# Order of the lh and hl convolutions, the filter tiles and the placing of the values

**Trace summary.** How to read it: one execution, slowest core, us unless ns; L and a number is a source line. 1 busy time by engine, 2 the same in 40 slices (tenths; PEclk the granted TensorE clock), 3 DMA queues, 4 the chain that set the end, 5 groups by cost and what they waited for, 6 DMA issues and landing times.

```text
span 602.3 us, 26234 instructions
## 1 busy us (share of the span) xinstructions
PE 473.0 (79%) x12018; PEld 264.3 (44%) x12018; DVE 440.5 (73%) x598; ACT 328.1 (54%) x478; POOL 128.3 (21%) x168
## 2 busy tenths in 40 slices
PE   0142678699879995999689987999598959998960
PEld 0041254355435562545445644555254625564520
DVE  4855185699778979599759976997887975853672
ACT  1690457438754686357733884468546672472320
POOL 2573003500360017000620045001700062000000
PEclk9999969799969996799859996999799986999885
DMA  7005600371636342642456063714355236014006
GB/s 155 4 1 122 166 3 3 89 182 21 138 69 157 70 109 67 152 106 47 99 126 163 5 139 76 178 41 110 70 141 115 64 81 146 3 40 108 3 1 139
DMA packets 27197, 52.89 MB, mean 88 GB/s; under 512 B 8432, under 2 KB 12752, under 8 KB 27088
## 3 DMA queue, kind: packets, MB, share of 16 engines
q1 hardware_dynamic: 26752, 51.03, 37.0%
q10 hardware_dynamic: 336, 0.19, 0.2%
HBM read 17.08 MB, written 16.78 MB: 56 GB/s over the span
## 4 chain that ended last, share of the span: by engine, by line
PE 40%; DVE 25%; SPq 11%; ACT 8%; issue 7%; DMA 4%; POOL 4%; DVEq 0%; ACTq 0%
PE scores L1039 9%; PE scores L1011 8%; SPq L415 6%; PE bank L1011 5%; PE scores L1031 5%; DVE bn L688 5%; PE group L1054 5%; SPq L428 5%; DMA x_all<-in_x 4%; POOL staged L348 4%; PE group L1060 4%; DVE values L900 3%; DVE x_all L877 3%; DVE lows L737 3%; DVE sums L733 2%
## 5 line engine op out<-in xcount | busy, mean ns | idle before, releaser
L1011 PE MATMUL scores<-stack,w_conv 64*32 64x512 f16 x4608 | 133.9, 380 | 2.5 <-DMA stack<-staged 1.4
L599 ACT ACTIVATE probs<-scores,t_unit 128x1024 f32<-128x1024 f32 x64 | 71.2, 1112 | 110.2 <-PE scores L1039 110.2
L348 POOL TENSOR_TENSOR staged<-low_low,staged 128x256 f16<-128x256 f32 x32 | 26.2, 819 | 353.6 <-ACT staged L516 353.5
L1011 PEld LDWEIGHTS scores<-stack,w_conv 64*32 64x32 f16 x4608 | 66.0, 92 | 74.4 <-issue 20.1
L911 DVE RECIPROCAL inv_sum<-group 128x256 f32<-128x256 f32 x32 | 56.0, 1750 | 43.8 <-PE group L1060 43.6
L1039 PE MATMUL scores<-quer,q_unit 32*64 32x256 f32 x1024 | 84.7, 453 | 0.0
L1011 PE MATMUL bank<-stack,w_conv 64*32 64x512 f16 (+1 forms) x2736 | 71.8, 355 | 2.0 <-issue 2.0
L1031 PE MATMUL scores<-bias_parts,flip_h 128*128 128x512 f16 x128 | 47.0, 455 | 27.9 <-DVE values L900 27.9
L1011 PEld LDWEIGHTS bank<-stack,w_conv 64*32 64x32 f16 x2736 | 60.1, 94 | 12.1 <-issue 4.5
L1039 PEld LDWEIGHTS scores<-quer,q_unit 32*64 32x64 f32 x1024 | 37.8, 155 | 47.8 <-issue 41.9
L348 POOL TENSOR_TENSOR staged<-sums,staged 128x256 f16<-128x256 f32 x64 | 53.8, 860 | 0.0
(11 more groups left out here) (128 smaller groups left out, 647.0 us busy)
## 6 DMA issues: line engine op xcount, KB each, us to landing
x_all<-in_x SPq DMA_DIRECT2D x128, 128.0 KB, 3.4
out<-x_all SPq DMA_DIRECT2D x128, 128.0 KB, 2.5
stack<-staged SPq DMA_DIRECT2D x96, 132.0 KB, 2.4
stack<-staged SPq DMA_DIRECT2D x32, 99.0 KB, 2.3
stack<-staged SPq DMA_DIRECT2D x32, 33.0 KB, 1.9
highs<-in_L_conv_rel_bias_table SPq DMA_DIRECT2D x8, 8.0 KB
probs<-in_L_conv_w_highout ACTq DMA_DIRECT2D x3, 36.0 KB, 4.1
probs<-in_L_conv_w_high ACTq DMA_DIRECT2D x2, 36.0 KB, 3.1
```

Source lines behind the costliest of these rows:

```text
L348: last = pool.tensor_tensor(low[:, band], whole, high[:, band], ALU.subtract)
L599: nc.scalar.activation(probs[:, u % 2], scores[u % 2][:, :, :, :], ACT.Exp, scale=t_unit[:, :]).then_inc(exped, 1)
L1011: last = nc.tensor.matmul(bank[BANK_OF[name]][C * t:C * t + C, at:at + HW * rows], w_conv[2 * C * half:2 * C * half + 2 * C, split, pair, ...
```

**Timings so far.**

| | before |
|---|---|
| median of 3 runs | 602.12 us (601.61 to 604.02) |
| profiled execution, its own time | 604.4 us |
| its span in the trace | 602.3 us |
| TensorE busy (matmul) | 473.0 us, 79% |
| VectorE busy | 440.5 us, 73% |
| ScalarE busy | 328.1 us, 54% |
| GpSimd busy | 128.3 us, 21% |
| mean granted TensorE clock | 0.902 of full speed |
| chain that ended last: PE / DVE / SP queue / ACT | 40% / 25% / 11% / 8% |
| exponential of one unit (L599), mean | 1112 ns |

**Reference program.**

```
ll, lh, hl, hh = dwt_haar(gn(x))                          # each 32 x 64 x 64
filt = relu(conv1x1(relu(conv3x3(cat(lh, hl), groups=2))))
v_in = depthwise3x3(conv1x1(ll))                          # only the value third is needed
v    = v_in * filt + v_in
q    = windows of 8 x 8 of roll(ll), normalised over the 8 channels of a head (4 heads)
attn = softmax((q q^T + bias) * temperature)              # 64 x 64 per window and head
out  = conv1x1(roll back(attn v))
lh2, hl2, hh2 = relu(conv3x3(cat(lh, hl, hh), groups=3))
y    = x + idwt_haar(out, lh2, hl2, hh2)
```

**Change tried.** The pair `lh_0`/`hl_0` moves behind `hidden(1)`, and `lh_1`/`hl_1` behind the second filter tile. ScalarE evicts `filt_1` ahead of `lh_1`. VectorE gates the first half of the values ahead of its third Haar chunk, evicts `lh_0` and `hl_0` behind it, and places the first tile of values ahead of its fourth Haar chunk. The second tile of values is placed by ScalarE, which then takes two exponentials before its fourth normalised chunk. TensorE waits for each placed tile only at the unit that first reads it. The stores of the previous image wait for tiles in the new order.

```diff
 BANK_OF = {... "v_1": 0, "hh_1": 1, "var": 7,
-           "lh_0": 2, "hl_0": 3, "filt_0": 6, "h1_2": 4, "h1_3": 5, "lh_1": 0, "hl_1": 1, "filt_1": 7, ...}
+           "filt_0": 6, "h1_2": 4, "h1_3": 5, "lh_0": 2, "hl_0": 3, "filt_1": 7, "lh_1": 0, "hl_1": 1, ...}
@@ sync, store_spread
-                        wait_tile(sp, during, ("hh_1", "hl_0", "h1_3", "hl_1")[q])
+                        wait_tile(sp, during, ("hh_1", "h1_3", "hl_0", "hl_1")[q])
@@ scalar
+            def place_values(img, j):
+                name = f"vt_{j}"
+                b = BANK_OF[name]
+                need(act, weighted, UNITS * img.i)
+                wait_tile(act, img, name)
+                for w in range(2):
+                    for s in range(2):
+                        last = nc.scalar.activation(*placing(j, w, s), ACT.Copy)
+                last.then_inc(evicted[b], 1)
@@ scalar, step_image
                 hidden(3)
                 if nxt is not None:
                     norm_chunk(nxt, 1)
+                filt(1)
                 need(act, merge_step, 4 * img.i)
                 high(0, 1)
-                filt(1)
                 if nxt is not None:
                     norm_chunk(nxt, 2)
+                place_values(img, 1)
+                exp_unit(img, 0)
+                exp_unit(img, 1)
+                if nxt is not None:
                     norm_chunk(nxt, 3)
-                for u in range(UNITS):
+                for u in range(2, UNITS):
                     exp_unit(img, u)
@@ vector, step_image
                     channel_affine(nxt)
+                gate_values(img, 0)
+                if nxt is not None:
+                    dwt(nxt, range(2, 3))
                 take_high(img, 0, 0)
                 take_high(img, 1, 0)
-                gate_values(img, 0)
-                if nxt is not None:
-                    dwt(nxt, range(2, 3))
                 gate_values(img, 1)
                 take_high(img, 1, 1)
+                place_values(img, 0)
                 if nxt is not None:
                     dwt(nxt, range(3, CH))
-                place_values(img, 0)
-                place_values(img, 1)
@@ tensor, step_image
-                high(0)
                 filt(0)
                 hidden(1)
+                high(0)
+                filt(1)
                 high(1)
-                filt(1)
                 pe.wait_ge(gated, 2 * img.i + 2)
                 ...
                 score(img, 0)
-                for name in ("h1_2", "h1_3", "vt_0", "vt_1"):
+                for name in ("h1_2", "h1_3"):
                     wait_evicted(pe, img, name)
                 for u in range(UNITS):
                     if u + 1 < UNITS:
                         score(img, u + 1)
+                    if u in (0, 2):
+                        wait_evicted(pe, img, f"vt_{u // 2}")
                     weigh(img, u)
```

More of the change, by code:

```diff
@@ L68 @@
 BANK_OF = {"ss_0": 0, "ss_1": 1, "v_0": 2, "hh_0": 3, "proj_0": 6, "proj_1": 7, "h1_0": 4, "h1_1": 5, "mean": 6,
-           "v_1": 0, "hh_1": 1, "var": 7, "lh_0": 2, "hl_0": 3, "filt_0": 6, "h1_2": 4, "h1_3": 5, "lh_1": 0, "hl_1": 1,
-           "filt_1": 7, "vt_0": 6, "vt_1": 7}
+           "v_1": 0, "hh_1": 1, "var": 7, "filt_0": 6, "h1_2": 4, "h1_3": 5, "lh_0": 2, "hl_0": 3, "filt_1": 7, "lh_1": 0,
+           "hl_1": 1, "vt_0": 6, "vt_1": 7}
 TILES = list(BANK_OF)
@@ L324, in taps, with placing @@
             return stack[2 * C * half:2 * C * half + 2 * C, slot, at:at + rows * PITCH].rearrange("p (r c) -> p r c", c=PITCH)[:, :, 0:HW]
+        def placing(j, w, s):
+            src = bank[BANK_OF[f"vt_{j}"]][N * w:N * w + N, :].rearrange("p (a s h d) -> p a s h d", s=2, h=HEADS, d=HD)
+            dst = values[N * w:N * w + N, HC * j:HC * j + HC].rearrange("p w (a s) h e -> p (w a) s h e", s=2)
+            at = 2 * HD * s + HD * w
+            return dst[:, :, s, :, at:at + HD], src[:, :, s, :, :]
         block = ctx.enter_context(nc.Block())
@@ L895, in place_values @@
                     for s in range(2):
[L896 to L900, removed]
+                        last = nc.vector.tensor_copy(*placing(j, w, s))
                 last.then_inc(evicted[b], 1)
@@ L937, in step_image @@
                     channel_affine(nxt)
-                take_high(img, 0, 0)
-                take_high(img, 1, 0)
                 gate_values(img, 0)
@@ L942, in step_image @@
                     dwt(nxt, range(2, 3))
+                take_high(img, 0, 0)
+                take_high(img, 1, 0)
                 gate_values(img, 1)
                 take_high(img, 1, 1)
+                place_values(img, 0)
                 if nxt is not None:
                     dwt(nxt, range(3, CH))
-                place_values(img, 0)
-                place_values(img, 1)
                 for g in range(GROUPS):
```

**Predicted.** The prediction took the loop from fills to fills (64.0 us) to bind after the change: 15 to 32 us lost over seven images, 3 to 5 us given back in the last, about 18 us in sum; 619 us, range 598 to 636.

**After the run.** New time over old: 1.0072, so slower.

The changed kernel takes 608.75 us (median of 20 executions) beside 603.93 us for the kernel before in the same session. The ratio is 1.0072, 95% interval 1.0049 to 1.0095: slower by 0.7%, where 619 us had been forecast, with a range from 598 to 636 us. The range holds it; the slowdown forecast was more than three times the one measured. The ratios in this document are taken over fast executions alone, so they are not exactly the quotient of the two medians printed with them.

A forecast was written before the change was run, and what follows sets the result against it.

The forecast's parts named there:

- Which loop binds: Of TensorE's loop and the 64.0 us loop of fills, loads, statistics and chunks, the second was expected to bind after the change.
- Why the chunk is late: VectorE's evictions and placed tile, and ScalarE's placed tile and two exponentials, make the fourth staged chunk end 3.2 to 5.6 us later.
- The slack: In the loop through the fills, about 1 us comes off the chunk's lateness, leaving 2.2 to 4.6 us in each of seven images.
- The step that failed: The last image, with no next one to prepare, gives back 3 to 5 us.
- the loop's term: The later fills, loads and statistics cost 2.2 to 4.6 us in each of seven images, 15 to 32 us.
- the 3 to 8 us an image that TensorE gains: On TensorE, shorter waits for placed and gated values, and perhaps a clock that stays up longer, save 3 to 8 us an image.
- The strongest way to the other side: Fills' loop has more slack, late chunk hides behind attention units, TensorE keeps about 3 us an image: near 578 us; faster 0.19.

**Why the prediction was right on the loop and wrong on the end.**

The cause of the outcome: the change makes the fourth normalised chunk of the next image late, and with it a chain of DMAs that hands itself from image to image, by 2.55 us an image on average, 17.8 us over seven images. TensorE, which the change did speed up, gives back 13.8 us, and only once, at the end. 17.8 - 13.8 is the 4.0 us between the spans (602.3 and 606.3 us). The forecast had the first of these terms 4 us too large and the second about 10 us too small.

- **Which loop binds.** The prediction held that two loops run side by side, TensorE's and the one of 20 fills, 16 loads, statistics, Haar chunks and normalised chunks, 64.0 us long, and that the second would bind after the change. It does: fills start every 66.64 us on average, against 64.09. With 3.4 us more of TensorE's work in each image (5.42 us for two sums where 1.98 us stood) the changed kernel stayed at 66.60 us and got 0.7% slower; the kernel before, with the same work, went to 66.87 us and got 4.4% slower. So the change exchanged two nearly tied loops for one that binds and an engine with room. The loads lie in this loop although they need nothing of the chunk: SyncE issues them in program order behind the fills. By the program they also wait for scores of the image before; in the kernel before four of them did so, 3.7 us in all, after the change none. The Trainium skill, DMA: Bandwidth & Descriptors, section "Anatomy of one DMA — SWDGE (gpsimd) path", says that a wait on a semaphore happens on the sequencer that issues, ahead of dispatch, and not on the DMA engines; by that rule all that stands behind a waiting fill waits with it, and the trace agrees for SyncE's queue: the fourth chunk, ready at 177.83 us, releases the fills at 177.91 us, and the 16 loads begin at 192.68 us, 0.10 us behind the end of the fills' 14.67 us.

- **Why the chunk is late.** The prediction put it 3.2 to 5.6 us later: on VectorE two evictions and a placed tile now stand ahead of the fourth Haar chunk, on ScalarE two exponentials ahead of the normalised chunk. Measured it is 2.5 us on average over seven images, under the low end: 3.4 to 3.7 us in the four images in which the chunk had come at its earliest before, about 2 us in two others, and nothing in image 2. The two scores ahead of the second exponential were short, as TensorE's clock was up: both together took 3.1 us (304.32 to 307.39), with 1.09 us for the products of one where 1.98 us stood before. Both orders count. With the fourth Haar chunk put back ahead of the placed tile, and the fourth normalised chunk ahead of the two exponentials, the loop fell to 64.41 us and the ratio from 1.0072 to 0.9938. With VectorE's order alone put back the chunk came 1.1 us earlier in most images, the loop fell by 0.3 us (66.30), the ratio was 0.9964 and the exponentials ended last. With ScalarE's order alone put back nothing was gained on the loop (66.83 us), since VectorE ended last, and the ratio was 1.0134 (1.0057 to 1.0210): TensorE then waited 46.1 us for exponentials instead of 8.2, and the span was 6.7 us over that of the changed kernel.

- **The slack.** The prediction took about 1 us of slack off the lateness of the chunk in each image, which left 2.2 to 4.6 us. On average nothing came off: the chunk was 2.5 us later and the loop 2.55 us longer. The forecast of 15 to 32 us for seven images holds the 17.8 us, but by luck: a lateness put too high and a slack that wasn't there partly cancelled, and without the slack the same terms give 22 to 39 us. The sum is loose as well: the middle of that term is 23.8 us, less 4 us for the end 19.8 us, where the prediction wrote about 18; and 602.12 + 18 is 620 us, where it wrote 619.

- **The step that failed.** The prediction let the last image, which has no next one to prepare, give back 3 to 5 us. The end gave back 13.8 us. That is about 10 of the 14 us by which the forecast sum of 18 us missed the 4.0 us between the spans; the other 4 us are the loop's term, 17.8 us where 22 us went into the sum. Of the 13.8 us, 5.2 us are the last image's own work, with its waits for gated and placed values (1.51 and 1.56 us) gone and its clock up; that alone is what the prediction thought of. The other 8.6 us are TensorE's lag. Before the change it reached the last convolutions 26.68 us after the fills had started, afterwards 18.06 us. The lag was there because TensorE finished the attention of one image late; the loop of fills hid what TensorE gained in every other image, and behind the last fills there is no further turn to hide it. The prediction had the 3 to 8 us an image that TensorE gains, and no part of them entered its sum; the loop hides them in each image but the last, and at the end they show. The gain itself was rightly sized: from the waits that went (27.9 and 8.5 us), those that came (6.5 us for exponentials, 7.8 us for the hidden tiles) and the 18.5 us less of busy time, an estimate is 5 us an image.

- **The strongest way to the other side.** It said that the fills' loop might have more slack, that the late chunk hides behind the attention units, and that the time then is near 578 us. The late chunk hid nowhere: the loop grew by as much as the chunk was late. The TensorE half of the change, put alone on the kernel before (tiles placed by two engines, waited for only where they are read), gave 594.88 us beside 603.73, ratio 0.9823: a real gain, small because the loop stayed at 64.01 us and because 22.0 us of waits for exponentials took the place of 27.9 us of waits for placed values.

- **Reading by the busiest engine.** The Trainium skill, Perfetto Trace Analysis, section "Identifying the Most-Contended Engine", advises to improve the engine with the highest occupancy first, and to judge TensorE's headroom by its arithmetic (MFU) or by the busy share of its weight loads, not by its matmul share. By weight loads TensorE is at 44% of the span before the change and by matmuls at 79%; VectorE is at 73%. Here the rule does not point to the gain: TensorE's matmul time fell by 18.5 us and VectorE's busy time by 7.9 us, and the kernel got slower, as no engine's occupancy shows the loop of transfers between images.

Two things stay open. With VectorE's order alone undone the trace shows 2.2 us of the roughly 6 us that the ratios give (4.4 us by the medians). And the kernel before with the placing split alone was expected to shed 8.6 us of lag and shed 4.5 us; the waits for exponentials are the likely reason, but no run took them away alone.

**What to carry to other kernels.**

In a kernel that pipelines over images, look for loops that pass from one iteration to the next (here fills, loads, statistics, chunks, fills), measure each by the distance of the same event in successive iterations, and count every reordering against each loop. Work moved ahead of the item that starts a transfer costs time in each iteration, as far as no other way to that item is longer, while a gain on an engine that isn't in the binding loop shows only once, at the end; size that end by the distance from the last transfer to the work that reads it. Where two engines feed the same item, undo both orders together as well: here that took 2.2 us off the loop, while VectorE's order alone took off 0.3 us and ScalarE's nothing. Where work moves from one engine to another, look for the wait that comes back under the new engine's name.

**What the runs showed of the hardware.**

ScalarE placed a tile of values out of PSUM in four copies of 64 partitions by 256 in 1.29 us, VectorE in 1.53 us:

```profile
306.07 1.29 ACT L617 ACTIVATE values<-group 64x256 f32<-64x256 f32 x4
```

In these rows TensorE's clock fell behind short waits. In the changed kernel, in its fourth image, TensorE waited 0.90 us for the gated values and ran two scores at full clock (granted clock 1.00 from 304.2 to 307.3 us); behind the next wait of 1.31 us, for the first exponential, the weigh ran at the lower level (granted 0.50 from 308.6 to 310.5 us):

```profile
306.25 1.09 PE L1056 MATMUL scores<-quer,q_unit 32*64 32x256 f32 x16
308.64 1.08 PE L1071 MATMUL group<-probs,values 128*32 128x64 f32 x32 [1.31 <-ACT probs L606]
...
315.23 0.65 PE L1071 MATMUL group<-probs,values 128*32 128x64 f32 x32
```

The 32 matmuls of a weigh took 1.08 us there and 0.65 us at 315.23. Not every wait does this: in the image before, behind waits of 0.17 and 0.83 us for exponentials, the weighs took 0.65 us each. In the kernel before, in its third image, TensorE waited 3.20 us for the gated values and 3.10 us for the placed ones, and the bias matmuls of the second score took 1.01 us, against 0.60 us after the change: the lower of the two levels (1.2 and 2.4 GHz), with a granted clock of 0.50. The Trainium skill, TensorE: Matmul & The Clock Gate, section "What's actually happening", has these two levels, with the lower one as the default that activity lifts; the trace agrees on the two levels.
